# Two payload one-hots in one VectorE operation, and 32 more tiles sorted instead of scattered, in a graph network kernel

## The diff under test

Both digits of a payload are kept as the two f16 halves of one f32 word. One VectorE operation with f32 output (one-hot of the row times the word) writes both row one-hots, interleaved; TensorE loads its weights from it with a stride of two f16. An offset of 2048 in the payload keeps the high half at least 1, so that the word is an ordinary f32 number; `decode` takes the offset off again with one more operation. 480 tiles of the first list are sorted and 304 scattered.

```diff
-SORTED_TILES = 448
+SORTED_TILES = 480
+OFFSET = 2048
...
-        row_payload = over(region_at + 4 * (LIVE - sort_words + SORT_BUFS * STEPS // 2), [SORT_BUFS, 2 * P], F16)
+        row_words_at = region_at + 4 * (LIVE - sort_words + SORT_BUFS * STEPS // 2)
+        row_word = over(row_words_at, [SORT_BUFS, P])
+        row_digit = row_word.bitcast(F16).rearrange("p s (m h) -> p s h m", h=2)
...
-        slot_of, row_of, pay_hi, pay_lo = [[carve(user, [NS]) for user in ("sort", "live")] for _ in range(4)]
+        slot_of, row_of, pay_word = [[carve(user, [NS]) for user in ("sort", "live")] for _ in range(3)]
...
-                step(e.scalar_tensor_tensor(out=payload[:, d, :], in0=s2, scalar=1.0, in1=valid,
+                step(e.scalar_tensor_tensor(out=payload[:, d, :], in0=s2, scalar=OFFSET + 1.0, in1=valid,
                                             op0=ALU.add, op1=ALU.mult))
                 e.tensor_single_scalar(s0, payload[:, d, :], 11, ALU.arith_shift_right)
                 step(e.tensor_single_scalar(s1, payload[:, d, :], 2047, ALU.bitwise_and))
-                e.tensor_copy(pay_hi[d], s0)
-                step(e.tensor_copy(pay_lo[d], s1))
+                digits = pay_word[d].bitcast(F16).rearrange("p (n h) -> p n h", h=2)
+                e.tensor_copy(digits[:, :, 1], s0)
+                step(e.tensor_copy(digits[:, :, 0], s1))
...
-            def sort_step(d, t, i, rows_, slots):
-
-                for half, pay in ((0, pay_hi[d]), (1, pay_lo[d])):
-                    ins = e.tensor_scalar(rows_(half), iota_cols[:, 0:P],
-                                          row_of[d][:, bass.ds(t, 1)], pay[:, bass.ds(t, 1)],
-                                          ALU.is_equal, ALU.mult)
+            def sort_step(d, t, i, words, slots):
+
+                ins = e.tensor_scalar(words, iota_cols[:, 0:P], row_of[d][:, bass.ds(t, 1)],
+                                      pay_word[d][:, bass.ds(t, 1)], ALU.is_equal, ALU.mult)
...
-                    e.tensor_single_scalar(gather_row[d][:, cols], s1[:, cols], 8, ALU.arith_shift_right
+                    step(e.tensor_scalar(s0[:, cols], s1[:, cols], float(OFFSET), float(OFFSET), ALU.max, ALU.subtract))
+                    e.tensor_single_scalar(gather_row[d][:, cols], s0[:, cols], 8, ALU.arith_shift_right
                                            ).then_inc(S["decoded"], 1)
...
             def sort_products(rows_, slots):
-                for bank, half in ((sort_hi, 0), (sort_lo, 1)):
+                for bank, half in ((sort_hi, 1), (sort_lo, 0)):
                     for h in range(2):
                         ins = t.matmul(bank[h][:, 0:HS + 1], rows_(half), slots(h), start=False, stop=False,
                                        skip_group_check=True)
...
-                        ins = sort_products(lambda half: row_payload[:, k, half * P:half * P + P],
+                        ins = sort_products(lambda half: row_digit[:, k, half, :],
                                             lambda h: slot_step[:, k, h * HS:h * HS + HS + 1])
```

More of the change, by code:

```diff
@@ L180, in gnn_moe_program @@
         decode_work = [carve("live", [NS], I32) for _ in range(3)]
-        assert 4 * (at["live"] - LIVE) - 2 * 4 * NS >= WIDE_RING * 4 * D
+        assert 4 * (at["live"] - LIVE) >= WIDE_RING * 4 * D
         onehot_bucket = carve("live", [2, NS], F16)
@@ L984, in visit_sort @@
                 buf = at_ * GROUP % SORT_BUFS + i
-                sort_step(1, t, i, lambda half: row_payload[:, bass.ds(buf, 1), half * P:half * P + P
-                                                            ].rearrange("p a m -> p (a m)"),
+                sort_step(1, t, i, row_word[:, bass.ds(buf, 1), :].rearrange("p a m -> p (a m)"),
                           slot_step[:, bass.ds(buf, 1), :].rearrange("p a m -> p (a m)"))
@@ L1051, in _ @@
                         k = g_ * GROUP + i
-                        sort_step(0, r * SORT_BUFS + k, i, lambda half: row_payload[:, k, half * P:half * P + P],
-                                  slot_step[:, k, :])
+                        sort_step(0, r * SORT_BUFS + k, i, row_word[:, k, :], slot_step[:, k, :])
             decode(0)
@@ L1635, in sort_tile @@
                 buf = at_ * GROUP % SORT_BUFS + i
-                return sort_products(lambda half: row_payload[:, bass.ds(buf, 1), half * P:half * P + P
-                                                              ].rearrange("p a m -> p (a m)"),
+                return sort_products(lambda half: row_digit[:, bass.ds(buf, 1), half, :].rearrange("p a m -> p (a m)"),
                                      lambda h: slot_step[:, bass.ds(buf, 1), h * HS:h * HS + HS + 1
```

## The program it belongs to

```python
def _srgnn_conv(x, W, b, src, dst, num_nodes):
    xl = x @ W.T + b
    msgs = xl[src]
    agg = jax.ops.segment_sum(msgs, dst, num_segments=num_nodes)
    cnt = jax.ops.segment_sum(jnp.ones((src.shape[0],), x.dtype), dst, num_segments=num_nodes)
    return agg / jnp.maximum(cnt, 1.0)[:, None]
...
input_in = _srgnn_conv(hidden, W_in, b_in, src, dst, n)
input_out = _srgnn_conv(hidden, W_out, b_out, dst, src, n)
```

## Baseline

| | us |
|---|---|
| kernel, unprofiled, median of 3 | 3097.56 |
| profiled execution, span | 4434.5 |
| TensorE busy (matmul) | 2745.1 |
| VectorE busy | 2093.1 |
| GpSimd busy | 2164.5 |
| ScalarE busy | 908.1 |

### Profiler output for the unedited kernel

One profiled execution on the slowest core, in us unless ns is written; L12 is line 12 of the kernel. 1 busy time (PEld: TensorE's weight loads), 2 busy tenths in 40 slices (PEclk: granted clock), 3 DMA queues, 4 the chain that ended last, 5 costly groups with the idle time before them and its releaser, 6 DMA issues. The chain is left out here.

```text
span 4434.5 us, 68226 instructions
## 1 busy us (share of the span) xinstructions
PE 2745.1 (62%) x14312; PEld 1616.8 (36%) x14313; DVE 2093.1 (47%) x6910; ACT 908.1 (20%) x1572; POOL 2164.5 (49%) x2165
## 2 busy tenths in 40 slices
PE   5211159977777777777764555555555555566896
PEld 2100025533333333333322333333333333345775
DVE  8201179975565556655552333443333433354221
ACT  4100026631112111111110010110111101112443
POOL 0777700035665555655645444444444444433786
PEclk9655589988888888888877777777777777787998
DMA  3100000022222222222222222222222222212444
GB/s 116 30 24 24 18 16 0 0 95 80 86 81 82 78 79 81 79 83 81 84 72 83 77 82 72 74 79 74 83 72 76 75 75 82 71 60 45 80 80 61
DMA packets 178175, 298.24 MB, mean 67 GB/s; under 512 B 51779, under 2 KB 123460, under 8 KB 178118
## 3 DMA queue, kind: packets, MB, share of 16 engines
q0 software_dynamic: 106560, 234.06, 19.8%
q10 hardware_dynamic: 44790, 35.90, 2.6%
q1 hardware_dynamic: 26768, 27.70, 2.0%
HBM read 255.56 MB, written 41.94 MB: 67 GB/s over the span
## 5 line engine op out<-in xcount | busy, mean ns | idle before, releaser
L431 POOL DMA_INDIRECT ring<-split_rows,live x782 | 791.5, 1012 | 923.4 <-DVE live L1035 381.8
L431 POOL DMA_INDIRECT over<-split_rows,gather_row x782 | 747.5, 956 | 933.0 <-PE bank L1674 681.5
L1600 PE MATMUL bank<-over,over 128*128 (+1 forms) x4920 | 1008.9, 354 | 143.1 <-issue 123.6
L1600 PEld LDWEIGHTS bank<-over,over 128*128 (+1 forms) x4920 | 485.9, 102 | 597.7 <-issue 351.9
L974 DVE TENSOR_SCALAR over<-iota_cols,live,live 128x128 f16 x1564 | 411.4, 319 | 119.9 <-issue 113.1
L392 POOL DMA_INDIRECT list<-sort,sort x336 | 332.7, 990 | 218.3 <-issue 111.0
L1674 PE MATMUL bank<-ring,dense 128*128 x980 | 329.5, 430 | 126.7 <-issue 100.1
L1714 PE MATMUL bank<-dense,dense 128*128 128x512 f32 (+1 forms) x600 | 262.0, 437 | 184.5 <-DVE dense L1183 174.1
L1675 PE MATMUL bank<-ones_col,dense 128*128 128x1 f16 x1960 | 334.9, 171 | 2.7 <-issue 2.5
L1674 PE MATMUL bank<-over,dense 128*128 x980 | 277.7, 386 | 94.5 <-issue 77.8
L614 ACT ACTIVATE over<-live,live 128x788 f16 x245 | 221.6, 945 | 492.2 <-remote 271.7
(11 more groups left out here) (304 smaller groups left out, 3927.7 us busy)
## 6 DMA issues: line engine op xcount, KB each, us to landing
norm<-in_x SPq DMA_DIRECT2D x20, 640.0 KB
ring<-split_rows,live POOLq DMA_INDIRECT x782
over<-split_rows,gather_row POOLq DMA_INDIRECT x782
split_rows<-over SPq DMA_DIRECT2D x10, 640.0 KB
in_edge_means<-dense ACTq DMA_DIRECT2D x50, 128.0 KB
dense<-in_x ACTq DMA_DIRECT2D x50, 128.0 KB
dense<-in_edge_means ACTq DMA_DIRECT2D x50, 128.0 KB
out<-dense ACTq DMA_DIRECT2D x25, 256.0 KB
```

The lines of the kernel that those rows point to most:

```text
L431: g.indirect_dma_start(out=rings[d][:, i % ring_slots[d], :], out_offset=None, in_=table[:], in_offset=bass.IndirectOffsetOnAxis(ap=gather ...
L1600: ins = t.matmul(bank[h][:, 0:HS + 1], rows_(half), slots(h), start=False, stop=False, skip_group_check=True)
```

## A guess before measuring

The prediction took the scatter, TensorE in the sort and mainly VectorE in the first list's visits as bounds. From 3097 us, -15 for moved tiles and -70 for visits gave 3012 us; it predicted 3015 us, range 2930 to 3085.

## Measured

The edit hardly moved the run time (+0.38%).

The changed kernel takes 3113.18 us (median of 13 runs, 3109.94 to 3116.12), the kernel before 3099.28 us in the same comparison (13 runs, 3087.86 to 3106.59). The ratio is 1.0038, 95% interval 1.0027 to 1.0050: slower by 14 us, where 85 us less were forecast. The change is small but clear of noise; it lies within half a per cent, to which the prediction gave a chance of 0.08.

A forecast was written before the change was run, and what follows sets the result against it.

The forecast's parts named there:

- Removing 32 scatters takes 42 us, 32 more tiles cost 21 us, together -15 us: First list's scatter and sort: 32 tiles moved from scattering to TensorE's sort save about 15 us net.
- The crawl of all engines during the scatter: First list's scatters, 114.7 to 557.4 us: TensorE, VectorE and input loads crawl, so the scatter is on the path.
- The price of a sorted tile, 0.67 us: First list's sort: TensorE is full, four matmuls of 0.167 us per tile, so 32 more tiles cost 21 us.
- VectorE's operations alone add up to 3.9 us a visit, about the estimated 3.8 us, so a third of the microsecond saved is gained: -70 us: First list's gather and sum, 245 visits: one one-hot replaces two, 0.3 us gained per visit, -70 us.
- The interleaved halves slow the weight loads: TensorE's weight loads: at 200 ns, 0.035 us more on each of 5,000 matmuls, +180 us, about 3190 us; slower 0.06.

## Afterwards

### Why the prediction was wrong

- **The main cause of the slowdown** is that GpSimd's indirect DMAs became longer. GpSimd sets the time of the first list's visits and of the second list's gathers, its DMAs back to back with 0.30 us between them, and with one row one-hot operation a tile instead of two, the 782 gathers of the first list take 800.2 us of GpSimd's time instead of 778.9. Those 21 us are most of the 25 us between the changed kernel's profile and the profile of the kernel before that lasted 3087.6 us; against another one of 3103.8 us it is 8 of 9 us. With the change's new words and 448 tiles still sorted, the kernel took 3114.57 us, 0.87% over the kernel before in the same comparison. With the same words made by two operations of 64 columns each, and nothing else altered, it took 3099.73 us, 0.22% over, and the gathers 786.9 us; with a single f16 operation in the kernel before (which leaves out the low digit's one-hot) it took 3106.30 us, 0.50% over. The profiles agree: the 336 scatters take 344.6 to 345.1 us in the four profiles with two operations a tile and 349.2 to 350.0 us in the three with one; the first list's gathers, which vary more, 776 to 792 us in four profiles with two, 798 and 800 us in the two with one f32 operation, and 790 us with one f16 operation. So what costs is mainly that one operation does the work of two, not the f32 output, and not TensorE's interleaved weights (median load 97 ns, before 96). The forecast had no term for this: it took GpSimd's DMAs as a fixed price, and VectorE's operations as costing only VectorE.

- **Which operation lengthens the gathers** can be counted in the traces. A gather that starts while VectorE is idle takes 945 to 948 ns on average in each of the seven profiles in which no gather is left out. In the changed kernel 228 of the 782 gathers start while VectorE writes a 788-column step, and 194 of them take 1.00 us or more; in the kernel before it was 71 and 18 (100 and 37 in its other profile). What these gathers take above 945 ns adds up to 29.6 us after and 6.4 us before, and the difference of 23.2 us covers the whole 21.3 us. The other two kernels with one operation have 221 and 206 gathers that start in a step, the other two with two operations 66 and 85. With two row one-hots a tile most gathers that start while VectorE is busy start in one of those (314, with 966 ns on average). Why the starts fall so in the visits was not isolated; in the sort it can be seen.

- **How VectorE reaches GpSimd in the sort.** The changed kernel's timeline (start, length of the group, engine, line, count in the group, idle time before), VectorE and then GpSimd:

```profile
502.41 0.42 DVE L980 TENSOR_SCALAR over<-iota_cols,sort 128x788 f16<-128x788 f16 x1
502.75 0.60 DVE L977 TENSOR_SCALAR over<-iota_cols,sort,sort 128x128 f32<-128x128 f16 x2
503.26 0.56 DVE L980 TENSOR_SCALAR over<-iota_cols,sort 128x788 f16<-128x788 f16 x1
503.74 0.33 DVE L977 TENSOR_SCALAR over<-iota_cols,sort,sort 128x128 f32<-128x128 f16 x1
504.84 0.35 DVE L977 TENSOR_SCALAR over<-iota_cols,sort,sort 128x128 f32<-128x128 f16 x1 [0.77 <-PE bank L1601]
505.10 0.42 DVE L980 TENSOR_SCALAR over<-iota_cols,sort 128x788 f16<-128x788 f16 x1
```

```profile
501.27 0.96 POOL L395 DMA_INDIRECT list<-sort,sort  x1 [0.31 <-issue]
502.54 1.12 POOL L395 DMA_INDIRECT list<-sort,sort  x1 [0.30 <-issue]
503.96 0.96 POOL L395 DMA_INDIRECT list<-sort,sort  x1 [0.30 <-issue]
505.23 1.12 POOL L395 DMA_INDIRECT list<-sort,sort  x1 [0.30 <-issue]
```

  A scatter that starts 0.1 us into a 788-column step (at 502.54 in the one from 502.41, at 505.23 in the one from 505.10) takes 1.12 us, the others 0.96 us. Starting in a step is not enough: in the kernel before 80 scatters that start 0.30 to 0.35 us into one take 0.96 us on average, and 79 that start 0.10 to 0.15 us into one take 1.12 us. In the changed kernel the step that starts in the later part of the lengthened scatter takes 0.56 us instead of 0.42; with two operations, or with one f16 operation, steps keep their 0.42 us. The Trainium skill, GPSIMD Engine Reference, "Key points", says that GpSimd shares its SBUF interfaces with VectorE and contends with VectorE instructions in a 2-port mode or with two SBUF inputs; the trace agrees that they delay each other, and no run here shows through which interface.

  This pattern of 0.96 and 1.12 us, two scatters in the 2.69 us that TensorE takes for four tiles, stands in both kernels from about 340 us on, with the scatters 1.34 us apart. They part between 250 and 340 us, here before (first) and after:

```profile
250.00:340.00 90.00, 89.97 (x526) 51.56 (x527) 89.14 (x355) 60.39 (x68) 66.32 (x69) 0.98 0.02 1
```

```profile
250.00:340.00 90.00, 90.00 (x527) 51.83 (x526) 66.62 (x213) 60.14 (x68) 67.48 (x66) 0.98 0.02 1
```

  With two row one-hots VectorE (third) has no idle time there and repeats its work of two tiles every 1.27 us; GpSimd's scatters, 1.26 us apart, fall into the one-hots and hardly any is lengthened (1 of the 29 that start between 260 and 300 us):

```profile
285.77 0.41 DVE L978 TENSOR_SCALAR over<-iota_cols,sort 128x788 f16<-128x788 f16 x1
286.11 1.07 DVE L974 TENSOR_SCALAR over<-iota_cols,sort,sort 128x128 f16<-128x128 f16 x4
287.04 0.41 DVE L978 TENSOR_SCALAR over<-iota_cols,sort 128x788 f16<-128x788 f16 x1
287.37 1.07 DVE L974 TENSOR_SCALAR over<-iota_cols,sort,sort 128x128 f16<-128x128 f16 x4
```

```profile
284.96 0.96 POOL L392 DMA_INDIRECT list<-sort,sort  x1 [0.30 <-issue]
286.22 0.96 POOL L392 DMA_INDIRECT list<-sort,sort  x1 [0.30 <-issue]
287.49 0.96 POOL L392 DMA_INDIRECT list<-sort,sort  x1 [0.30 <-issue]
```

  With one, VectorE waits for TensorE 23 of these 90 us, so it works at TensorE's pace already, and every second scatter is lengthened. From the 100th to the 168th scatter 94.8 us pass instead of 89.3; from there to the 304th 185.6 and 185.5 us. So it is the rhythm that VectorE falls into once it has time to spare that lengthens the scatters.

- **"Removing 32 scatters takes 42 us, 32 more tiles cost 21 us, together -15 us"** failed. The forecast took the 42 us of scatters for time on the path. The crawl of all engines during the scatter stands only in the one profiled execution of 4434.5 us; in the two others of the kernel before TensorE works without a pause between 330 and 440 us (110 of 110 us in the one of 3087.6 us), and the sort runs at full pace beside the scatter from 250 us on. Whichever of the two ends last counts. In the kernel before, VectorE waits 25.9 us for the scattered list after the sort; with 480 tiles sorted the scatters end 37 us earlier (529.4 against 566.2 us) but the sort ends later and decoding waits for TensorE instead. In the kernel with two operations a tile the move of 32 tiles made the first gather start 6.7 us later (581.1 against 574.4 us), beside one-operation one-hots 2.3 us earlier (577.7 against 580.0), where the scatters before the move end later (last start 571.6 us). So the move was worth between +7 and -2 us in place of -15. The price of a sorted tile, 0.67 us, was right: the sort's last row one-hot starts at 565.5 us after and at 544.6 us before, 21 us for 32 tiles.

- **"VectorE's operations alone add up to 3.9 us a visit, about the estimated 3.8 us, so a third of the microsecond saved is gained: -70 us"** failed, and it is the step that cost the forecast most: VectorE was not what the visits waited for. The saving on VectorE was right in kind: one operation of 346 ns on average (310 estimated) replaces two of 315, 0.9 us a visit, and VectorE's busy time in 970 us of visits fell from 715 to 575 us. But a visit takes 1015.9 / 245 = 4.15 us and not 3.8, and GpSimd fills it: 3.19 gathers at 1.30 us from start to start. The forecast counted each gather by its busy 1.02 us and left out the 0.30 us between two, so GpSimd seemed to need 3.3 us and to have room. TensorE had even less room than assumed, too: with a quarter of the first list's gathers left out the visits still took 4.07 us each (996 us for the stage, and 999 us with the quicker one-hots), in which VectorE's wait for TensorE at the ends of the buckets grew from 96 to 196 us when it had the quicker one-hots. So by these two single runs VectorE was third behind two limits 2% apart.

- **"The interleaved halves slow the weight loads"**, the way named to a slower kernel with +180 us, did not happen: the median load took 97 ns, before 96. The kernel ended on that side, but by another way and by 14 us.

### What to carry to other kernels

When GpSimd issues indirect DMAs back to back, its load is the time from start to start, not the busy time of one; compare that with the stage before counting any gain on another engine. An engine that is not the limit can still lengthen the one that is: judge a change of VectorE's operations by the mean length of GpSimd's DMAs as well, and by what VectorE is writing when they start. And where a profile is much longer than the timed run, its waits are those of that execution; take another profile before reading a stage's limit from it.

### What was not expected of the hardware

- Indirect DMAs on GpSimd took 0.94 to 0.96 us undisturbed, with 0.30 us between two. A scatter that started 0.10 to 0.15 us into VectorE's write of 128x788 f16 took 1.12 us, one that started 0.30 to 0.35 us into it 0.96 us. The mean of the 782 gathers varied between two executions of one kernel, 996 and 1013 ns, which made 13 of the 16 us between the two.
- Splitting one VectorE operation in two, more work for VectorE, shortened GpSimd's 336 scatters from 349.3 to 345.0 us and its 782 gathers of the first list from 798.1 to 786.9 us (one profile of each).
- Weights read with a stride of two f16 load as fast as packed ones (97 and 96 ns), and a 128-column VectorE operation with f32 output takes 342 ns where f16 output takes 305.
